# Attention stage of a graph network: zeroing of two tables moved between engines and steps

## The diff under test

The zeros of the first table go from ScalarE to SyncE: in each of its first four steps it issues every fourth piece, that is, three pieces of the table (in step 0 three and a half) and, in steps 1 to 3, a small rest. The index loads of groups 0 and 1 are issued ahead of the steps. The second table's block g is zeroed in step g + 4; the last four follow the loop.

```diff
@@ -28,6 +28,7 @@
 ZEROS = 4
 RING = 6
 STORE_LAG = 6
+FIRST_CLEARS = 4
 
 fp32 = mybir.dt.float32
 int32 = mybir.dt.int32
@@ -348,6 +349,9 @@
                 sp.dma_start(block_of(ends_h, g), h[:, s, :, :].rearrange("p j d -> p (j d)")
                              ).then_inc(h_kept[s], 16)
 
+            def clear_next(g):
+                sp.dma_start(block_of(clears, g), c["zero"][:, 0:clears.shape[2]]).then_inc(cleared, 16)
+
             def step(g, k, s):
                 if past(g, 2):
                     sp.wait_ge(src_in[s], 16 * T * k)
@@ -355,11 +359,20 @@
                     sp.wait_ge(K.same_ready, g - 1)
                     sp.wait_ge(K.saved, g - 1)
                     sp.sem_inc(sc.ticks, 1)
-                index_loads(sp, K, g, k, s, idx_d, row_d)
-                sp.dma_start(block_of(clears, g), c["zero"][:, 0:clears.shape[2]]).then_inc(cleared, 16)
+                if past(g, 2):
+                    index_loads(sp, K, g, k, s, idx_d, row_d)
+                if isinstance(g, int) and g < FIRST_CLEARS:
+                    for part, zeros in own_clears[g::FIRST_CLEARS]:
+                        sp.dma_start(part, zeros).then_inc(own_cleared, 16)
+                if past(g, FIRST_CLEARS):
+                    clear_next(g - FIRST_CLEARS)
                 if past(g, 1):
                     keep(g - 1, 1 - s)
+            for g in (0, 1):
+                index_loads(sp, K, g, 0, g, idx_d, row_d)
             sweep(sp, groups, step)
+            for g in range(groups - FIRST_CLEARS, groups):
+                clear_next(g)
             keep(groups - 1, (groups - 1) % 2)
             for s in range(2):
                 sp.wait_ge(x_kept[s], 16 * ((groups + 1 - s) // 2))
@@ -438,8 +451,6 @@
 
         @block.scalar
         def _(act):
-            for part, zeros in own_clears:
-                act.dma_start(part, zeros).then_inc(own_cleared, 16)
             act.wait_ge(ones_ready, 1)
 
             def norms(g, s):
```

## What the kernel has to compute

```
def _L0_gnn_ref(x, beta, edge_index):        # x here is h
    row, col = edge_index, each with one loop per node added
    norm = norm of the rows of x
    alpha = exp(beta * sum(x[row] * x[col]) / (norm[row] * norm[col]) - amax[row])
    alpha = alpha / segment_sum(alpha, row)[row]
    return segment_sum(alpha[:, None] * x[col], row)
```

## The kernel as it stood

| what | before |
| --- | --- |
| median of three runs | 5010.6 us |
| profiled execution's own time | 5011.65 us |
| its span | 5010.0 us |
| GpSimd (POOL) busy over the span | 2861.6 us (57%) |
| ScalarE (ACT) busy over the span | 2594.6 us (52%) |
| POOL busy from 127 to 250 us | 97.68 of 123 us |
| TensorE busy from 127 to 250 us | 26.17 of 123 us |
| start of the first gather of the next stage | 975.06 us |

### Its profile

How to read it: one execution, slowest core, us unless ns; L and a number is a source line. 1 busy time by engine, 2 the same in 40 slices (tenths; PEclk the granted TensorE clock), 3 DMA queues, 4 the chain that set the end, 5 groups by cost and what they waited for, 6 DMA issues and landing times. The chain is left out here.

```text
span 5010.0 us, 66566 instructions
## 1 busy us (share of the span) xinstructions
PE 3245.4 (65%) x14308; PEld 2194.0 (44%) x14308; DVE 2637.1 (53%) x9367; ACT 2594.6 (52%) x6523; POOL 2861.6 (57%) x2454
## 2 busy tenths in 40 slices
PE   0222112277777777799996888888699999622222
PEld 0111111144444444455553655555477777522222
DVE  2444444267777777588884333333388888511111
ACT  3555555345555544688884433333399999500000
POOL 3777777656666666222224777777411111377777
PEclk9555555588888888899998888998899999855555
DMA  8555555556666665455553333333334444333333
GB/s 310 147 147 147 145 141 146 142 162 179 179 179 180 182 185 140 151 205 200 206 204 109 69 67 66 67 66 66 73 132 142 141 142 141 105 59 61 59 59 47
DMA packets 417101, 669.78 MB, mean 134 GB/s; under 512 B 91554, under 2 KB 195175, under 8 KB 415324
## 3 DMA queue, kind: packets, MB, share of 16 engines
q1 hardware_dynamic: 237286, 441.38, 26.5%
q0 software_dynamic: 172480, 193.43, 20.4%
q10 hardware_dynamic: 7222, 33.88, 1.8%
HBM read 358.61 MB, written 309.81 MB: 133 GB/s over the span
## 5 line engine op out<-in xcount | busy, mean ns | idle before, releaser
L266 POOL DMA_INDIRECT agg<-msg_out,msg_target x392 | 628.2, 1602 | 304.2 <-DVE msg_target L253 113.1
L242 PE MATMUL att_sums<-att_val,att_same 128*128 128x130 f32 x784 | 184.3, 429 | 760.9 <-ACT att_val L456 402.3
L242 PEld LDWEIGHTS att_sums<-att_val,att_same 128*128 128x128 f32 x784 | 171.8, 332 | 773.1 <-issue 773.1
L289 POOL DMA_INDIRECT att_x_ends<-in_x,att_idx x392 | 389.2, 993 | 178.9 <-issue 114.3
L242 PE MATMUL conv_sums<-conv_x_dst,conv_same 128*128 128x128 f32 x784 | 180.3, 423 | 461.0 <-DMA conv_x_dst<-xw,conv_idx 218.4
L289 POOL DMA_INDIRECT msg_a_ends<-agg,msg_idx x392 | 384.0, 980 | 139.9 <-issue 117.9
L1219 POOL TENSOR_TENSOR gru_inv<-gru_var,power 128x4 f32<-128x4 f32 x98 | 146.7, 1497 | 506.9 <-DVE gru_var L1256 506.9
L1450 POOL DMA_DIRECT2D out_rows<-ff_res x98 | 53.0, 541 | 632.3 <-ACT ff_xw L1614 630.6
L242 PEld LDWEIGHTS conv_sums<-conv_x_dst,conv_same 128*128 128x128 f32 x784 | 168.0, 325 | 473.4 <-issue 273.4
L266 POOL DMA_INDIRECT out_rows<-conv_out,conv_target x196 | 315.0, 1607 | 89.7 <-issue 66.8
L266 POOL DMA_INDIRECT agg<-att_out,att_target x196 | 316.2, 1613 | 84.8 <-issue 54.3
(11 more groups left out here) (193 smaller groups left out, 10143.5 us busy)
## 6 DMA issues: line engine op xcount, KB each, us to landing
msg_nagg<-agg SPq DMA_DIRECT2D x98, 260.0 KB, 8.0
x<-msg_nx SPq DMA_DIRECT2D x98, 260.0 KB, 7.2
gru_x<-x SPq DMA_DIRECT2D x98, 260.0 KB, 2.7
agg<-zero SPq DMA_DIRECT2D x49, 512.0 KB
ends_x<-att_x_ends SPq DMA_DIRECT2D x49, 512.0 KB, 2.7
ends_h<-att_h SPq DMA_DIRECT2D x49, 512.0 KB, 4.0
msg_row<-in_dst_row SPq DMA_DIRECT2D x98, 256.0 KB, 4.0
msg_nx<-in_x SPq DMA_DIRECT2D x98, 256.0 KB, 7.2
```

The costliest lines, as they stand in the source:

```text
L242: product = nc.tensor.matmul(sums[:, j, 0:columns], K.same[:, s, i, (j - first) * P:(j - first + 1) * P], rows[:, s, i, :], start=(i == fi ...
L266: pool.indirect_dma_start(table[:, :], bass.IndirectOffsetOnAxis(ap=K.target[:, s, j:j + 1], axis=0), out[:, s, j, :], None, compute_op=AL ...
L289: pool.indirect_dma_start(rows[:, s, j, :], None, source[:, :], bass.IndirectOffsetOnAxis(ap=K.idx[:, r, at + j:at + j + 1], axis=0)).then ...
```

## Measured

Run time stayed within half a per cent, down by 0.21%.

The changed kernel took 4997.53 us (median of 13 runs, 4992.87 to 5001.98) against 5005.94 us before, in as many runs: a ratio of 0.9979, 95% interval 0.9971 to 0.9988. That is 0.21% faster, about 10.5 us of 5006, with 0.12 to 0.29% in the interval. The two medians are 8.4 us apart (0.17%); the ratio fits the means, which are 10.4 us apart.

A forecast was written before the change was run, and what follows sets the result against it. GpSimd was taken to set the pace; zeros, gathers and loads in one queue at 420 GB/s put the first add at 86 us instead of 102.2, 16 us less, kept to the stage's end: 4995 us, range 4985 to 5006.

The forecast's parts named there:

- GpSimd's start sets the stage's end: Attention stage: GpSimd sets the pace and its later rate is unchanged, so the 16 us lead stays to the stage's end.
- index loads between portions start the gathers earlier: Head: with keeps and index loads between portions of zeros, the third group's gathers take 48 to 58 us, the fourth's 67 to 77.
- ScalarE's release: Head: ScalarE, standing in its issues of zeros until 52.1 us, is freed at once; first group's statistics start at 31.7 us.
- the postponed zeros: 2 MB of the second table's zeros move from before the first add into later steps and end under the last adds.
- its sum of the head: Estimate in one queue at 420 GB/s: first add starts at 86 us instead of 102.2, 16 us less.
- the first drain: Head: 13.7 MB of zeros, with gathers and index rows, drain by 45 us; first keep and third index load land at 48.
- The two later intervals: Head: 19 us from the third group's gathers to the fourth's at 67 us, then on to the first add at 86.
- The way to slower: Index loads and keeps queue behind zeros; at 304 GB/s 33 MB land at about 118 us, 16 us late: 5026 us; slower 0.07.

## Afterwards

### Why the prediction was right, and where its size was off

**The main cause.** Issuing the zeros in portions, with norming, stores and index loads done between them, is what made the kernel faster. With the rest of the change kept and all pieces issued up front, the first add starts at 99.96 us (ScalarE issuing) or 103.99 us (SyncE issuing) and the kernel takes what it took before (ratios 0.9999 and 1.0007). With the pieces in four portions it starts at 91.50 us (SyncE) or 89.34 us (ScalarE), and the ratios are 0.9979 and 0.9975. In the kernel before, the 16 gathers of the third and fourth groups ran one after the other from 80.48 to 100.3 us, when nearly all zeros had landed (ScalarE's queue moved 0.67 MB after 80 us), and the store of the third group's rows, which the first add waits for, landed at 101.2; now the gathers run from 52.4 and from 72.6 us, under the zeros, and that store lands at 90.5.

Two things bring the third group's gathers forward by 28.1 us. The index load ahead of them is issued at 38.62 us instead of 59.43, since no engine that it hangs on stands long in the issues of zeros: that is 20.8 us. From its issue to the gathers it then takes 13.8 us instead of 21.1: that is 7.3 us. With all pieces up front, ScalarE stood until 49.5 us or SyncE until 51.3, the load was issued at 56.8 or 60.0, and took another 21.4 or 22.3. No run issues all pieces up front from an engine that the load doesn't hang on, so what each of the two is worth by itself wasn't tested.

Postponing the second table's zeros doubles the gain, but only beside the portions: portions without it bring the first add from 102.18 to 96.66 us (ratio 0.9989, interval 0.998 to 0.9998), both together to 91.50; postponing without portions leaves the time where it was.

**That GpSimd's start sets the stage's end: right.** The prediction let a lead at the first add stay to the end of the stage. The lead is 10.68 us at the first add and 10.58 us at the next stage's first gather, and 0.9979 of 5006 us is 10.5 us less.

**That index loads between portions start the gathers earlier: right.** The third group's gathers moved from 80.48 to 52.42 us.

**That ScalarE's release belongs to the gain: right, but not by itself.** The prediction named ScalarE's stand until 52.1 us as the reason for the late index load, and its release among what the change does. With all pieces on SyncE, ScalarE began at 31.1 us, and the first add still came at 103.99, as SyncE then stood until 51.3. With portions on ScalarE, which then stands only 8.9 us at the start and 4.2 to 4.5 us in each of two groups, the gain was whole. What has to go is the long unbroken stretch of zeros on an engine that the index load hangs on, be it ScalarE or SyncE.

**That the postponed zeros cost nothing later: right, though what they bring wasn't told.** The prediction left their 2 MB out of its sum of the head and gave them no time of their own. With them back in their own steps the first add starts at 96.66 us, so 5.16 of the 10.68 us hang on them, given the portions. Without portions they, with the two index loads put first, bring 2.2 us (99.96 against 102.18). Bytes count in full only once the gathers no longer come last. That the put-off zeros end under the last adds was right: from the last gather to the next stage it is 58.0 us after and 57.7 before.

**The size: 16 us were forecast at the first add, 10.7 came.** The term that failed is the first drain: the third index load was to land at 48 us and its gathers started at 52.42, 4.4 of the 5.5 us that are missing (the first add was forecast at 86 us and came at 91.5). Its 48 us fit 16.3 MB at 420 GB/s from 9 us (13.7 MB of zeros, the first 16 gathers, rows of indices and a store of 1 MB); the trace has 17.62 MB moved by 52.4 us, 0.33 of them in loads ahead of the zeros, and the first of the zeros issued at 10.1 us. The transfers of the changed kernel from 0 to 52.4 us (packets, MB, share of 16 engines):

```profile
DMA packets 3559, 17.62 MB, mean 336 GB/s; under 512 B 1216, under 2 KB 1728, under 8 KB 2624
...
q1 hardware_dynamic: 2341, 16.23, 76.9%
...
q0 software_dynamic: 512, 1.05, 5.2%
...
q10 hardware_dynamic: 704, 0.33, 2.3%
```

17.29 MB at the measured 411 GB/s are 42.1 us, and 10.1 + 42.1 is 52.2. About 1 MB more than the sum had went out ahead of or beside the index load (2.4 us); the later start and the lower rate make up the rest. The two later intervals, 19 us each in the sum, measured 20.2 (72.61 - 52.42) and 18.9 (91.50 - 72.61). So the mechanism held and one term was short. The time of 4997.5 us is 2.5 us above the forecast of 4995 and in its range, but that closeness is partly luck: the 16 us were taken from 5010.6 us, the median of three runs, while the kernel before took 5005.94 over 13; from there the forecast would have been 4990. Of the gain, 10.5 of 16 us came, and with 0.12 to 0.29% in the interval it isn't shown that it passed the 0.2% of the forecast.

**The way to slower** had the same bytes move at 304 GB/s, the mean of the first 130 us. That mean holds the empty start and the slack after the zeros; while the queue was full the rate was 411.

### What to carry to other kernels

Where a long transfer must be done before some later step, cut it, and put the small loads and stores that the next steps wait for between the pieces: the bulk ends no later (the last packets of ScalarE's queue of zeros fell between 87 and 88 us both before and with portions on ScalarE), and the work of the engines goes on under it. See that no engine on the chain of the next steps stands long in issues of the bulk; a move to another engine of that chain brought nothing here. Ask first whether the head is bound by bytes or by a chain: bytes taken out of it gave 5.2 us here when the chain ran under the transfers, and with all else at most 2.2 us when it came after them. Sum the bytes of such a head in full (stores, index rows, gathers), at the rate of a full queue and not at the mean of a window that holds idle time.

### What the runs showed of the hardware

A queue of its own doesn't keep a small load from waiting for the bulk in another queue. In the kernel before, the third index load was issued at 59.43 us and its gathers started at 80.48. The queues of the kernel before from 59 to 80 us (packets, MB, share of 16 engines):

```profile
q10 hardware_dynamic: 573, 7.57, 85.6%
...
q1 hardware_dynamic: 491, 1.17, 14.2%
```

Packets were nearly even, 573 against 491, but bytes were 7.57 against 1.17 MB: the queue with 2 MB pieces had 13.2 KB per packet, the other 2.4 KB per packet. The Trainium skill, DMA: Bandwidth & Descriptors, section Queues, rings and completion order, states that each transfer engine takes turns between the queues it has work for, a packet at a time. The trace agrees, in all three kernels whose ScalarE queue held the zeros: nearly even counts of packets (573 to 491 here, 525 to 454 with portions, 587 to 518 from 57 to 78 us with all pieces up front and the rest of the change kept), and so a small share of bytes for the queue with small packets. With portions in one shared queue the wait was no longer: 13.8 us from issue to gathers (38.62 to 52.42), against 16.5 us with portions on ScalarE and 21.1 us before. With all pieces up front in the shared queue it was 22.3 us (60.03 to 82.36).

The Trainium skill, DMA: Bandwidth & Descriptors, section Issuing engines are not separate DMA queues, says that issuing from several engines saves only the sequencers' issuing time. The two kernels with portions agree: 0.9979 with SyncE and 0.9975 with ScalarE, their intervals overlapping.

An issue can block its engine. ScalarE's issues in the kernel before:

```profile
8.24 19.38 ACTq L442 DMA_DIRECT2D agg<-zero  x13
...
27.65 15.24 ACTq L442 DMA_DIRECT2D out_rows<-zero  x1
```

The first 13 pieces, 26.2 MB, took ScalarE 19.38 us to issue, and the last three, 0.4 MB, another 24.5 us (15.24 and, for two of them, 9.21). With all sixteen on SyncE, it took 19.2 and 21.9 us there. The eight pieces that ScalarE issued up front with portions, 13.8 MB, took 8.9 us.
